# Four depthwise-separable convolutions in one kernel: a new order of the middle slot's tiles and of VectorE's sums, and one relu moved to ScalarE

**Trace summary.** How to read it: one execution, slowest core, us unless ns; L and a number is a source line. 1 busy time by engine, 2 the same in 40 slices (tenths; PEclk the granted TensorE clock), 3 DMA queues, 4 the chain that set the end, 5 groups by cost and what they waited for, 6 DMA issues and landing times.

```text
span 727.8 us, 40608 instructions; the slowest of 8 cores (723.6 to 727.8 us)
## 1 busy us (share of the span) xinstructions
PE 690.7 (95%) x19732; PEld 368.9 (51%) x19732; DVE 617.5 (85%) x334; ACT 447.8 (62%) x261; POOL 12.0 (2%) x23
## 2 busy tenths in 40 slices
PE   0889999999999999999999999999999999999995
PEld 0344444445455455554555555455544554555453
DVE  3899999999199899999649899999919989999950
ACT  0766676666466566766465666566646666666543
POOL 1000000000000000000100000000100000000000
PEclk9999999999999999999999999999999999999999
DMA  8543234210000000000000000000000123321333
GB/s 245 188 156 105 83 128 153 75 49 5 3 18 4 18 5 4 4 4 4 4 18 4 18 4 5 3 5 4 4 4 18 53 106 156 156 89 71 156 156 154
DMA packets 8514, 44.24 MB, mean 61 GB/s; under 512 B 992, under 2 KB 2848, under 8 KB 7968
## 3 DMA queue, kind: packets, MB, share of 16 engines
q1 hardware_dynamic: 8064, 40.95, 15.5%
q10 hardware_dynamic: 288, 0.70, 0.3%
HBM read 20.74 MB, written 19.35 MB: 55 GB/s over the span
## 4 chain that ended last, share of the span: by engine, by line
PE 89%; DMA 4%; ACT 3%; issue 2%; DVE 1%; SPq 0%; ACTq 0%
PE ps L309 45%; PE ps L367 31%; PE ps L318 11%; DMA img<-x_dram 4%; ACT z L423 2%; PE ps L314 1%; ACT img L436 1%; DVE zv L513 1%; ACT zv L413 0%; DVE img L504 0%; DVE pw_bn L489 0%; ACT img L404 0%; SPq L209 0%; ACTq L433 0%; ACTq L428 0%
## 5 line engine op out<-in xcount | busy, mean ns | idle before, releaser
L513 DVE SCALAR_TENSOR_TENSOR zv<-img,small,zv 128x1792 f32<-128x1792 f32 (+1 forms) x288 | 594.1, 2079 | 56.4 <-ACT zv L413 45.6
L309 PE MATMUL ps<-img,diag 32*32 32x448 f32 (+1 forms) x8688 | 369.1, 546 | 4.4 <-DVE img L504 4.1
L367 PE MATMUL ps<-z,pw_bn 32*32 32x448 f32 x8064 | 264.3, 544 | 10.7 <-ACT z L423 7.5
L423 ACT ACTIVATE z<-ps 128x1792 f32<-128x1792 f32 x84 | 139.9, 1666 | 184.5 <-PE ps L318 184.5
L309 PEld LDWEIGHTS ps<-img,diag 32*32 32x32 f32 (+1 forms) x8688 | 141.3, 114 | 218.5 <-issue 194.4
L367 PEld LDWEIGHTS ps<-z,pw_bn 32*32 32x32 f32 x8064 | 171.5, 103 | 85.7 <-issue 22.6
L436 ACT ACTIVATE img<-ps,bias 128x1792 f32<-128x1792 f32 x84 | 147.4, 1758 | 64.8 <-PE ps L367 64.8
L413 ACT ACTIVATE zv<-img,small 128x1792 f32<-128x1792 f32 x84 | 157.4, 1876 | 0.3
L318 PE MATMUL ps<-zv,small 32*32 32x448 f32 x2688 | 134.2, 544 | 2.8 <-issue 1.9
L318 PEld LDWEIGHTS ps<-zv,small 32*32 32x32 f32 x2688 | 58.9, 103 | 32.2 <-issue 17.5
L404 ACT ACTIVATE img<-img 128x1800 f32<-128x1800 f32 (+1 forms) x7 | 12.3, 1762 | 18.0 <-DMA img<-x_dram 18.0
(11 more groups left out here) (25 smaller groups left out, 11.3 us busy)
## 6 DMA issues: line engine op xcount, KB each, us to landing
out_dram<-img SPq DMA_DIRECT2D x21, 900.0 KB, 4.9
img<-x_dram SPq DMA_DIRECT2D x18, 900.0 KB, 5.3
img<-x_dram SPq DMA_DIRECT2D x3, 1125.0 KB, 14.4
pw_bn<-pw_dram ACTq DMA_DIRECT2D x1, 576.0 KB, 14.5
halo<-img SPq DMA_DIRECT2D x3, 112.0 KB
img<-img SPq DMA_DIRECT2D x3, 112.0 KB, 2.0
halo<-img SPq DMA_DIRECT2D x3, 84.0 KB
img<-img SPq DMA_DIRECT2D x3, 84.0 KB, 2.1
```

The lines of the kernel that those rows point to most:

```text
L309: nc.tensor.matmul(to, weights, row_pair(part, l, g, row, dx), start=start, stop=stop)
L367: last = nc.tensor.matmul(ps[m % 2][q * GROUP:(q + 1) * GROUP, s, 0:BLK], pw_bn[part, layer(t), k, og * GROUP:(og + 1) * GROUP], z_of(t, k ...
L423: nc.scalar.activation(z[:, q % Z_SLOTS, :, :], ps[m % 2][:, :, 0:BLK], ACT.Copy).then_inc(z_ready, 1)
L513: nc.vector.scalar_tensor_tensor(out=to, in0=src, scalar=tap_weight(layer(t), g, tap), in1=to, op0=ALU.mult, op1=ALU.add).then_inc(sem, 1)
```

**Timings so far.**

| what | value |
|---|---|
| median of 3 runs | 734.32 us (730.5 to 799.36) |
| profiled execution | 729.6 us, span 727.8 us on core 3 |
| TensorE busy | 690.7 us (95%) |
| VectorE busy | 617.5 us (85%) |
| ScalarE busy | 447.8 us (62%) |
| chain that ended last | TensorE 89%, DMA 4%, ScalarE 3%, issue 2%, VectorE 1% |
| granted TensorE clock | 0.996 to 0.999 on the eight cores |

**Reference program.**

```python
y = relu(x)
y = conv(y, dw_kernel, 3x3, padding="SAME", groups=96)   # depthwise
y = y + dw_bias
y = conv(y, pw_kernel, 1x1, padding="SAME")              # pointwise, 96 -> 96
y = y + pw_bias
inv = gamma * rsqrt(moving_var + 1e-3)
x = y * inv + (beta - moving_mean * inv)
```

**Patch.** Three things. The middle slot (slot 1) of each task that doesn't start a layer runs its narrow tiles first, then the merges, then its wide tiles; the other slots keep wide, narrow, merges. VectorE does the first sum of the next slot between the last two sums of a slot, except in a layer's first task, and a sum waits for the one before it in its own slot instead of for all sums begun. The input relu of slot 1 goes to ScalarE. The diff, with the new function `relu_input` untouched and left out:

```diff
--- before.py
+++ after.py
@@ -42,7 +42,7 @@
 TENSOR_TAPS = [(2, 0), (1, 0), (0, 0), (2, 2), (1, 2), (0, 2)]
 OWN = len(TENSOR_TAPS)
 TAP_ORDER = [CENTRE, (0, 1), (2, 1)] + TENSOR_TAPS
-SCALAR_RELU = (2,)
+SCALAR_RELU = (1, 2)
 
 PAIRS = LAYERS * GROUPS
 GAMMA, VAR, PW_BIAS, BETA, MEAN, DW_BIAS = range(6)
@@ -306,12 +306,12 @@
                 to = ps[m % 2][block * GROUP:(block + blocks) * GROUP, q, 0:BLK]
                 weights = diag[part, g, at:at + blocks, :].rearrange("p k o -> p (k o)")
                 if not any(in_halo(l, row + r * SUBS) for r in range(SUB_ROWS)):
-                    nc.tensor.matmul(to, weights, row_pair(part, l, g, row, dx), start=start, stop=stop)
-                    return
+                    return nc.tensor.matmul(to, weights, row_pair(part, l, g, row, dx), start=start, stop=stop)
                 for r in range(SUB_ROWS):
                     y = row + r * SUBS
                     src = halo[part, g, dx:dx + W] if in_halo(l, y) else window(part, l, g, y, 1, dx)[:, 0, :]
-                    nc.tensor.matmul(to[:, r * W:(r + 1) * W], weights, src, start=(start and r == 0), stop=stop)
+                    last = nc.tensor.matmul(to[:, r * W:(r + 1) * W], weights, src, start=(start and r == 0), stop=stop)
+                return last
 
             def merge(m, t, g, q, block, stop):
                 part = slice(q * GROUP, (q + 1) * GROUP)
@@ -335,20 +335,39 @@
                 bank_free(m)
                 first = starts_layer(t)
                 more = not first and g in MORE_SLOTS
-                doubles = ([] if more else [(1, 0)]) + [(2, 0), (2, 2)] + ([(1, 2)] if first else [])
-                for n, tap in enumerate(doubles):
-                    for a in (0, 2):
+
+                def wide(fresh):
+                    taps = ([] if more else [(1, 0)]) + [(2, 0), (2, 2)] + ([(1, 2)] if first else [])
+                    for n, tap in enumerate(taps):
+                        for a in (0, 2):
+                            for b in range(BANDS):
+                                last = tile(m, t, g, b, a, 2, tap, start=(fresh and n == 0), stop=(not fresh and n == len(taps) - 1))
+                    return last
+
+                def narrow(fresh):
+                    pairs = (((1, 0) if more else (0, 0), (2, 0)), ((0, 2) if first else (1, 2), (2, 2)))
+                    for n, (upper, lower) in enumerate(pairs):
+                        for a in (0, 2):
+                            for b in range(BANDS):
+                                tile(m, t, g, b, a, 1, upper, start=(fresh and n == 0))
+                                tile(m, t, g, b, a + 1, 1, lower, start=(fresh and n == 0))
+
+                def merges(stop):
+                    pe.wait_ge(zv_ready, GROUPS * t + g + 1)
+                    for block in range(SUBS):
                         for b in range(BANDS):
-                            tile(m, t, g, b, a, 2, tap, start=(n == 0))
-                for upper, lower in (((1, 0) if more else (0, 0), (2, 0)), ((0, 2) if first else (1, 2), (2, 2))):
-                    for a in (0, 2):
-                        for b in range(BANDS):
-                            tile(m, t, g, b, a, 1, upper)
-                            tile(m, t, g, b, a + 1, 1, lower)
-                pe.wait_ge(zv_ready, GROUPS * t + g + 1)
-                for block in range(SUBS):
-                    for b in range(BANDS):
-                        last = merge(m, t, g, b, block, stop=True)
+                            last = merge(m, t, g, b, block, stop=stop)
+                    return last
+
+
+                if g == 1 and not first:
+                    narrow(True)
+                    merges(False)
+                    last = wide(False)
+                else:
+                    wide(True)
+                    narrow(False)
+                    last = merges(True)
                 last.then_inc(dw_done, 1)
 
             def z_of(t, k, part, b):
@@ -504,52 +523,71 @@
                     nc.vector.tensor_scalar(flat_rows(g, slot, rows), flat_rows(g, slot, rows), 0.0, None, ALU.max
                                             ).then_inc(relu_by_vector, 1)
 
+
+            landed = {}
             partial = [0]
 
+            def taps_of(t, g):
+                return SUMMED_FIRST if starts_layer(t) else SUMMED_MORE if g in MORE_SLOTS else SUMMED
+
             def add(t, g, tap, first, rows, src, sem):
-                q = GROUPS * t + g
-                dve.wait_ge(zv_partial, partial[0])
-                to = zv[:, q % ZV_SLOTS, first:first + rows, :]
+                to = zv[:, (GROUPS * t + g) % ZV_SLOTS, first:first + rows, :]
                 nc.vector.scalar_tensor_tensor(out=to, in0=src, scalar=tap_weight(layer(t), g, tap), in1=to,
                                                op0=ALU.mult, op1=ALU.add).then_inc(sem, 1)
 
-            def sum_taps(t, g):
+            def sum_tap(t, g, k):
                 l, n = layer(t), strip(t)
-                whole = slice(0, PARTITIONS)
-                input_ready(dve, t, g)
-                dve.wait_ge(zv_begun, GROUPS * t + g + 1)
-                taps = SUMMED_FIRST if starts_layer(t) else SUMMED_MORE if g in MORE_SLOTS else SUMMED
-                for tap in taps:
-                    dy, dx = tap
-                    row = ROWS * n + dy - 1
-                    if ends_layer(t) and l > 0 and dy == (0 if HALO_ROW[l] == "below" else 2):
-
-                        dve.wait_ge(far_copied, 16 * GROUPS * l)
-                    first, rows = 0, ROWS
-                    edges = [r for r in range(ROWS) if in_halo(l, row + r)]
-                    if edges:
-
-                        dve.wait_ge(near_copied, 16 * GROUPS * l)
-                        if l > 1:
-                            dve.wait_ge(halo_zeroed, 2 * (l - 1))
-                        add(t, g, tap, edges[0], 1, halo[:, g:g + 1, dx:dx + W], zv_partial)
-                        first, rows = (1 if edges[0] == 0 else 0), ROWS - 1
-                    src = window(whole, l, g, row + first, rows, dx)
-                    if tap == taps[-1]:
-                        if edges:
-                            partial[0] += 1
-                        add(t, g, tap, first, rows, src, zv_ready)
-                    else:
-                        add(t, g, tap, first, rows, src, zv_partial)
-                        partial[0] += 2 if edges else 1
+                taps = taps_of(t, g)
+                dy, dx = taps[k]
+                row = ROWS * n + dy - 1
+                if k == 0:
+                    input_ready(dve, t, g)
+                    dve.wait_ge(zv_begun, GROUPS * t + g + 1)
+                else:
+                    dve.wait_ge(zv_partial, landed[t, g, k - 1])
+                if ends_layer(t) and l > 0 and dy == (0 if HALO_ROW[l] == "below" else 2):
+
+                    dve.wait_ge(far_copied, 16 * GROUPS * l)
+                first, rows = 0, ROWS
+                edges = [r for r in range(ROWS) if in_halo(l, row + r)]
+                if edges:
+
+                    dve.wait_ge(near_copied, 16 * GROUPS * l)
+                    if l > 1:
+                        dve.wait_ge(halo_zeroed, 2 * (l - 1))
+                    add(t, g, taps[k], edges[0], 1, halo[:, g:g + 1, dx:dx + W], zv_partial)
+                    partial[0] += 1
+                    first, rows = (1 if edges[0] == 0 else 0), ROWS - 1
+                last = k == len(taps) - 1
+                if last and edges:
+                    dve.wait_ge(zv_partial, partial[0])
+                add(t, g, taps[k], first, rows, window(slice(0, PARTITIONS), l, g, row + first, rows, dx),
+                    zv_ready if last else zv_partial)
+                if not last:
+                    partial[0] += 1
+                    landed[t, g, k] = partial[0]
 
             dve.wait_ge(borders_ready, 1)
             relu_input(0)
-            for t in range(TASKS):
+            for l in range(LAYERS):
+                t0 = l * STRIPS
                 for g in range(GROUPS):
-                    sum_taps(t, g)
-                    if g == 0 and layer(t) == 0:
-                        relu_input(strip(t) + 1)
+                    for k in range(len(SUMMED_FIRST)):
+                        sum_tap(t0, g, k)
+                    if g == 0 and l == 0:
+                        relu_input(1)
+                slots = [(t, g) for t in range(t0 + 1, t0 + STRIPS) for g in range(GROUPS)]
+                sum_tap(*slots[0], 0)
+                for i, (t, g) in enumerate(slots):
+                    taps = len(taps_of(t, g))
+                    for k in range(1, taps - 1):
+                        sum_tap(t, g, k)
+
+                    if i + 1 < len(slots):
+                        sum_tap(*slots[i + 1], 0)
+                    sum_tap(t, g, taps - 1)
+                    if g == 0 and l == 0:
+                        relu_input(t + 1)
 
 
 def kernel(**inputs):
```

**Estimate beforehand.** TensorE was taken to bound the steady part, with VectorE close behind. Saving 0.95 us in each of 24 tasks gives 23 us; 22 us were taken off the usual 731, forecasting 709 us, range 704 to 718 us.

**Effect.** New time over old: 0.9922, so faster.

The changed kernel takes 725.75 us (median of 8 runs, 723.37 us the lowest); the kernel before took 733.97 us in the same comparison. The ratio is 0.9922, with a 95% interval of 0.9900 to 0.9943: 0.8% faster, some 5.7 us, where 22 us were forecast. The medians are over all executions, also those in which the cores of one die ran at a lower granted clock and took longer; the ratio and its interval are over the others, so it is nearer to 1 than the quotient of the medians.

What follows compares the result with a forecast made beforehand.

Steps and rivals of the forecast that it cites:

- each change of tile width: On TensorE inside a slot, weight loads sit idle where tile width changes; one change was to cost about 0.5 us.
- Two changes fewer per task: Middle slot ends wide before the third slot's wide start; about 0.95 us saved per task, 23 us over 24 tasks.
- The new order of the sums: On VectorE, two dependent neighbours per task instead of eight; 0.7 us less, so eleven sums take 22.25 us.
- TensorE task of 22.45 us: TensorE's new time per task after the saved width changes, with VectorE's 22.25 us under it.
- The early sum of the next slot: Each slot's last sum waits for ScalarE's next-slot start; TensorE might stall 1.5 us per task, giving 745 us; no separate chance.
- The relu on ScalarE: In the first layer, slot 1's relu leaves VectorE, about 1.0 us per task, into ScalarE's 1.88 us load wait.

**Why the prediction was wrong: the load queue's idle time was taken for TensorE's.**

**The main cause.** The prediction said that each change of tile width costs TensorE 0.5 us, since its weight loads sit idle 0.73 and 0.70 us there against 0.2 us between batches of one width. Two changes fewer per task were to save 0.95 us. The two together save 0.34 us: a steady task went from 23.41 to 23.07 us. That price is the step that failed, and it was almost three times too high: 0.17 us for a change instead of 0.5. (By the rows it rested on, two changes would even have been 0.53 + 0.50 = 1.03 us.) The missing 0.61 us in each of 24 tasks are 14.6 us, most of the 16.3 us between the forecast gain of 22 us and the measured one of some 5.7 us; 24 x 0.34 = 8.2 us were left to gain, and about 3 us of them went back in the last layer, which the forecast had no term for.

The weight loads' rows show when weights were loaded, not when the array worked. Behind a change of width the loads run ahead (33 within 0.51 us), and by the reading that the counts below bear out, that lead shows at the next change as idle loads. The windows of the kernel before say so; a middle slot there, with a wide stretch, three stretches of the narrow part, and the next wide one (the columns are length, then busy time and, in brackets, instructions of each engine):

```profile
308.40:310.05 1.65, 1.65 (x37) 0.59 (x32) 1.65 (x2) 1.52 (x1) 0.00 (x0) 1.00 0.00 0
310.05:311.03 0.98, 0.98 (x41) 0.49 (x34) 0.98 (x2) 0.24 (x1) 0.00 (x0) 1.00 0.00 0
311.03:311.97 0.94, 0.94 (x50) 0.61 (x34) 0.94 (x1) 0.00 (x0) 0.00 (x0) 1.00 0.07 17
311.97:313.10 1.13, 1.13 (x47) 0.35 (x29) 1.09 (x2) 0.00 (x0) 0.00 (x0) 1.00 0.00 0
313.10:314.75 1.65, 1.65 (x38) 0.58 (x32) 1.61 (x2) 1.52 (x1) 0.00 (x0) 1.00 0.00 0
```

The first busy column, the matmuls, has no idle time in any window, although both idle times of the loads lie in this stretch. Its ends are modelled, so this alone proves little; the count does. A task has 18 rounds of 32 loads of narrow tiles (merges and pointwise pass included); six rounds of the pointwise pass take 5.77 us, 0.96 us each. It has 14 batches of eight loads of wide tiles, 0.375 us apart. That makes 18 x 0.96 + 14 x 0.375 = 22.5 us. What is left is 0.9 us with three wide stretches (23.41) and 0.5 us with two (23.07). So a wide stretch with both its changes costs about 0.3 us by this estimate and 0.34 us by the difference of the two kernels, a third of 0.95, and the rest of the idle time of the loads costs nothing.

Two runs bear it out. With eight tiny wide tiles put back ahead of the middle slot's narrow ones the full idle of 0.73 us returned and the task took only 0.42 us more, 23.52 us against 23.10 us by the same mean. With the narrow-first order moved from the middle slot to the third, next to another slot instead of the pointwise pass, the task took the same 23.08 us; the loads there ran quickly for three rounds behind the change (0.76 us each) and then at 0.95 us.

The Trainium skill, TensorEngine Tiling (Array Packing), Key Properties, says that a change of tiling mode drains the engine. In this trace the weight loads stop at each change, for 0.70 to 0.73 us, as a drain would have it; that the modelled matmuls show no idle there neither confirms nor excludes it, and the price of a pair of changes is the 0.34 us above. The Trainium skill, TensorE: Matmul & The Clock Gate, Part 3, The mechanism, says that the engine pulls weight loads ahead of running matmuls where they go to other row groups or to the background weight buffer; 33 loads within 0.51 us behind a change fit that.

**VectorE.** The new order of the sums was to bring eleven of them to 22.25 us, as sums of different slots side by side keep the shorter pitch of 2.00 us (2.12 us within a slot). That was right in size: they took 22.29 us. But it was worth nothing. TensorE's real task of 23.07 us is just what the old order of the sums could follow (eleven in 23.04 us). With the tile order alone the kernel took 724.18 us, ratio 0.9924, against 0.9922 for the whole change. The forecast was right for VectorE and needed a TensorE task of 22.45 us, which never came.

**The early sum of the next slot.** The prediction feared that each slot's last sum would wait for ScalarE's start of the next slot and stall TensorE for 1.5 us per task. That didn't come: in tasks without loads, halo rows or stores a task takes the same 23.07 us as with the old sums.

**The first layer.** The relu on ScalarE fitted into the wait for the load as forecast, but the six tasks of the layer were to become 5.7 us shorter and became shorter by nothing to 2.2 us (151.1 us before; 151.1 after, and 148.9 to 149.2 us in three other executions with the new tile order). With the relu back on VectorE its six tasks took 149.0 us. ScalarE's wait for the third slot's load ahead of a PSUM copy is one thing that holds it: with that relu moved behind the write-out they took 147.0 us, which is still not the 140.4 us of the other layers. The rest stays open.

**The last layer.** Not in the prediction at all. The six tasks took 144.0 us before and 145.0 us after, against 142.4 and 140.4 us in a layer without stores: the stores cost 1.6 us before and 4.6 us after. Without the stores of six strips they took 140.3 us and the kernel 718.42 us. So 3 us of gain were given back to the stores. The stops lie in the middle slot above all: over the six tasks it took 32.9 us against 29.4 us in a layer without stores, 3.5 of the 4.6 us. They follow the slot whose narrow tiles come first: with that order given to the third slot, the third slot took 3.2 us more in the last layer and the middle one 0.9 us. With a change of width put back ahead of the middle slot's narrow tiles the last layer still took 147.7 us against 143.0 us. So what makes the new order sensitive isn't the missing change of width ahead of its narrow tiles; what it is stays open.

**What to carry to other kernels.**

Idle time of the weight-load queue is not idle time of the matmuls: before pricing it, count the stretch in rounds at the steady pace of each tile shape and see what is left, or compare whole periods of the kernel with one more and one fewer of the thing. A speed-up of a second engine is only worth what the first engine's new period leaves uncovered, so a small miss in the first term can make the other parts of a change worth nothing. A steady stretch's gain holds only for stretches like it; look apart at those with loads and stores.

**What the runs showed of the hardware.**

- With 448 float32 columns, 32 loads and matmuls on 32x32 tiles take 0.96 us a round in the steady state, where eight on 32x64 tiles take 0.375 us a batch. Four such batches cover as many 32x32 blocks as two rounds, in 1.5 us instead of 1.9 us.
- A sum on VectorE (128x1792) that doesn't depend on the one before it starts 2.00 us after it, a dependent one 2.12 us.
- While stores ran, TensorE's weight loads stopped for 1.3 to 1.94 us at a time, two to four times in six tasks on each core, with nothing to wait for; without the stores no stop in these tasks was longer than 0.8 us. One such stop of 1.49 us made its slot 1.40 us longer, unlike the 0.70 to 0.73 us of idle loads at a change of width, of which a pair costs the task 0.34 us.
